# A recursive mixture of experts on one core: where TensorE reads the expert's number, and the order of the second products of a pair

### Which function is being tuned?

```python
for r in range(R):                       # R, E, TOPK = 4, 4, 2;  h = 256, F = 1024
    flat = cur.reshape(-1, h)
    logits = flat @ Wg[r] + bg[r]
    vals, idx = jax.lax.top_k(logits, TOPK)
    w = jax.nn.softmax(vals, axis=-1)
    cw = jnp.sum(jax.nn.one_hot(idx, E, dtype=flat.dtype) * w[..., None], axis=1)
    hmid = jax.nn.gelu(jnp.einsum('nh,ehf->enf', flat, W1) + b1[:, None, :])
    y = jnp.einsum('enf,efh->enh', hmid, W2) + b2[:, None, :]
    out = jnp.einsum('ne,enh->nh', cw, y)
    cur = cur + out.reshape(b, s, h)
```

### Which lines change?

In `down` the loop over the two tiles of a pair moves inside the loops over slices of the weights. In `phase` the expert's number of a pair is read in its second piece, and those of the four single tiles are read in the last pieces of the last four pairs.

```diff
             def down(u, p, q, e):
                 n = q * PIECES + p
                 pe.wait_ge(lo_ok, n + 3)
-                for v in range(windows_of(u)):
-                    if p == 0:
-                        pe.wait_ge(y_ok, q + 1 + v)
-                    for c in range(PIECE_F):
-                        at = WIN * (windows_of(u) * c + v)
-                        for part, gs in ((0, g_hi), (0, g_lo), (1, g_hi)):
-                            mm = pe.matmul(ps[:, y_bank(u, v), 0:D], gs[:, p % 2, at:at + WIN],
-                                           w2[part][:, ds(e, 1), PIECE_F * p + c, :].rearrange("p o d -> p (o d)"),
-                                           start=(p == 0 and c == 0 and part == 0 and gs is g_hi),
-                                           stop=(p == PIECES - 1 and c == PIECE_F - 1 and part == 1))
+                for c in range(PIECE_F):
+                    for part in range(2):
+                        w_f = w2[part][:, ds(e, 1), PIECE_F * p + c, :].rearrange("p o d -> p (o d)")
+                        for v in range(windows_of(u)):
+                            if p == 0 and c == 0 and part == 0:
+                                pe.wait_ge(y_ok, q + 1 + v)
+                            at = WIN * (windows_of(u) * c + v)
+                            for gs in (g_hi, g_lo)[:2 - part]:
+                                mm = pe.matmul(ps[:, y_bank(u, v), 0:D], gs[:, p % 2, at:at + WIN], w_f,
+                                               start=(p == 0 and c == 0 and part == 0 and gs is g_hi),
+                                               stop=(p == PIECES - 1 and c == PIECE_F - 1 and part == 1))
                 mm.then_inc(y_mult, 1)

             def phase(ph, grp, rnd):
                 ex, other = ph + 1, 1 - grp
-                e = expert(entry_of(grp, 0))
+                alone = []
                 for u in range(UNITS):
                     q, s = ph * UNITS + u, u % 2
                     for p in range(PIECES):
...
-                        hidden(u, p, ph, e)
-                        if p == 0 and u == 0 and not is_at(q, 0):
-                            e_before = expert(entry_of(grp, 0) - 1)
+                        hidden(u, p, ph, e if u >= PAIRED else None)
+                        if p == 0 and u == 0:
+                            e_before = None if is_at(q, 0) else expert(entry_of(grp, 0) - 1)
+                        if p == 1 and u < PAIRED:
+                            e = expert(entry_of(grp, u))
+                        if p == PIECES - 1 and PAIRED - (UNITS - PAIRED) <= u < PAIRED:
+                            alone.append(expert(entry_of(grp, PAIRED + len(alone))))
...
-                        if p == 2:
-                            e_next = expert(entry_of(grp, u + 1)) if u + 1 < UNITS else None
-                    e_before, e = e, e_next
+                    e_before, e = e, alone[u + 1 - PAIRED] if PAIRED <= u + 1 < UNITS else None
```

### What did one profiled run look like?

One profiled execution on the slowest core, in us unless ns is written; L12 is line 12 of the kernel. 1 busy time (PEld: TensorE's weight loads), 2 busy tenths in 40 slices (PEclk: granted clock), 3 DMA queues, 4 the chain that ended last, 5 costly groups with the idle time before them and its releaser, 6 DMA issues. The chain is left out here.

```text
span 2342.2 us, 48778 instructions
## 1 busy us (share of the span) xinstructions
PE 1985.2 (85%) x15564; PEld 1774.0 (76%) x15565; DVE 1463.3 (62%) x3350; ACT 1020.9 (44%) x2249; POOL 763.5 (33%) x586
## 2 busy tenths in 40 slices
PE   3048892299999998999999999999978895899898
PEld 2045482299999998999998999999965663789754
DVE  8985786157675774775765757757738775453322
ACT  1023363155555554555554555555543441453232
POOL 7001100404435523634453255246025000236133
PEclk9998995599999999999999999999989997899999
DMA  3003631212323322323232233233231000015232
GB/s 78 4 2 129 168 128 75 63 37 75 84 66 89 82 58 75 92 60 80 76 85 68 64 89 82 59 80 89 83 110 38 1 1 1 5 26 196 102 117 81
DMA packets 166152, 169.82 MB, mean 73 GB/s; under 512 B 72476, under 2 KB 149124, under 8 KB 164636
## 3 DMA queue, kind: packets, MB, share of 16 engines
q1 hardware_dynamic: 87260, 113.08, 15.6%
q0 software_dynamic: 78656, 53.66, 9.8%
HBM read 91.56 MB, written 75.65 MB: 71 GB/s over the span
## 5 line engine op out<-in xcount | busy, mean ns | idle before, releaser
L1215 PE MATMUL mo_ps<-mo_x_part,mo_staged 128*128 128x256 f32 x3840 | 497.8, 279 | 16.5 <-issue 9.0
L1331 ACT ACTIVATE mo_g<-mo_ps,mo_bias 128x256 f32<-128x256 f32 (+1 forms) x896 | 348.6, 440 | 313.3 <-PE mo_ps L1215 169.3
L1215 PEld LDWEIGHTS mo_ps<-mo_x_part,mo_staged 128*128 128x128 f32 x3840 | 466.9, 189 | 21.0 <-issue 14.3
L1241 PE MATMUL mo_ps<-mo_w_hi,mo_g_hi 128*128 x1536 | 451.6, 294 | 4.7 <-DVE mo_g_lo L1562 4.0
L1135 POOL DMA_INDIRECT mx_sorted<-h,mo_place x192 | 269.5, 1404 | 558.4 <-issue 451.4
L1241 PE MATMUL mo_ps<-mo_w_hi,mo_g_lo 128*128 x1536 | 434.2, 283 | 0.0
L1241 PE MATMUL mo_ps<-mo_w_lo,mo_g_hi 128*128 x1536 | 434.1, 283 | 0.0
L1339 ACT CAST mo_g_hi<-mo_g 128x512 fp32r<-128x512 f32 (+1 forms) x448 | 250.8, 560 | 284.4 <-PE mo_ps L1241 280.1
L1147 POOL DMA_INDIRECT mo_y_rows<-my_sorted,mo_place x168 | 253.4, 1508 | 282.6 <-issue 261.0
L1562 DVE TENSOR_TENSOR mo_g_lo<-mo_g,mo_g_hi 128x512 fp32r<-128x512 f32 (+1 forms) x448 | 272.4, 608 | 77.9 <-ACT mo_g_hi L1339 77.8
L1241 PEld LDWEIGHTS mo_ps<-mo_w_hi,mo_g_hi 128*128 128x128 f32 x1536 | 292.8, 191 | 9.2 <-issue 6.8
(11 more groups left out here) (413 smaller groups left out, 3479.8 us busy)
## 6 DMA issues: line engine op xcount, KB each, us to landing
mo_x<-mx_sorted SPq DMA_DIRECT2D x80, 256.0 KB, 3.2
my_sorted<-mo_y SPq DMA_DIRECT2D x80, 256.0 KB, 3.3
mo_w_lo<-in_mo_w_dram SPq DMA_DIRECT2D x4, 2048.0 KB, 18.0
mx_sorted<-la_zeros SPq DMA_DIRECT2D x2, 3072.0 KB, 15.2
x_sorted<-la_zeros SPq DMA_DIRECT2D x1, 4626.0 KB, 38.1
ex_x<-x_sorted SPq DMA_DIRECT2D x36, 128.5 KB, 2.2
h_sorted<-la_zeros SPq DMA_DIRECT2D x1, 4608.0 KB, 40.5
ex_h_rows<-h_sorted SPq DMA_DIRECT2D x36, 128.0 KB, 2.0
```

The lines of the kernel that those rows point to most:

```text
L1215: mm = pe.matmul(ps[:, HID + p % 2, PAIR * c:PAIR * c + PAIR], staged[:, p % 2, part, a, 128 * c:128 * c + 128], x_part[:, s, xs, a, :], s ...
L1241: mm = pe.matmul(ps[:, y_bank(u, v), 0:D], gs[:, p % 2, at:at + WIN], w2[part][:, ds(e, 1), PIECE_F * p + c, :].rearrange("p o d -> p (o d)"),
L1331: out = nc.scalar.activation(g[:, p % 2, width * c:width * c + width], ps[:, HID + p % 2, at + width * c:at + width * c + width], ACT.Gelu ...
```

### What were the times without the change?

| what | value |
|---|---|
| median time | 2343.01 us |
| profiled execution's own time / its span | 2344.04 / 2342.2 us |
| mean granted TensorE clock | 0.953 of full speed |
| TensorE matmul busy (PE) | 1985.2 us, 85% of the span |
| TensorE weight loads (PEld) | 1774.0 us, 76% |
| VectorE (DVE) busy | 1463.3 us, 62% |
| ScalarE (ACT) busy | 1020.9 us, 44% |
| GpSimd (POOL) busy | 763.5 us, 33% |

### Faster or slower?

New time over old: 0.9919, so faster.

The changed kernel takes 2325.09 us (median of 4, 2323.68 to 2327.42) against 2343.66 us before (median of 4, 2342.75 to 2347.82). The ratio is 0.9919, 95% interval 0.9906 to 0.9932: 18.6 us faster. The forecast was 2332 us, 2322 to 2341.

The account below looks back on a forecast made before the run. The prediction took TensorE to bound the kernel where the change acts, its remaining idle time mostly in single tiles. Its terms summed as 2343 - 13 + 2 = 2332 us, with 2322 to 2341 us in 8 of 10 cases.

Parts of the forecast that it names:

- the read and not the GELU makes the gaps: Before single tiles' first products, reading the next expert's number, not ScalarE's GELU, causes TensorE's 15.1 us idle in 21 gaps.
- removing these gaps gives 13 us: Moving the reads from single tiles into pairs gives back most of the 15.1 us idle, say 13 us.
- a little returns as waits on the GELU: In single tiles, a little of the 15.1 us returns as waits on the GELU, whose chain is nearly as long.
- the new order saves no work: Second products: the stationary operand still changes for each matmul, so their number and their 0.12 us stay.
- the earlier wait for the second tile's bank costs 2 us: In pairs' second products, the wait moves from seventh to third matmul, 0.48 us earlier; where VectorE has routing, adds 2 us.
- The large loss of 38 us: Eviction late in most of 80 pairs, 0.48 us each: 38 us less 13 gained, 2368 us; chance of slower 0.07.

### Why was the prediction right in direction and too small in size?

The main cause of the 18.6 us: TensorE no longer reads the next expert's number behind a single tile's transposes, in the third of the four pieces of each single tile that another one follows. Moving the reads alone, with the second products in their old order, gave 2322.4 us against 2344.3, 21.9 us. The new order of the second products took about 3 us of that back.

**That the read and not the GELU makes the gaps: right.** The trace put 11.3 of 15.1 us down to ScalarE's GELU. With the read moved by a few instructions inside the same piece, and no GELU touched, the kernel fell to 2329.8 us. With GpSimd's scatters of rows left out, no gap of the single tiles carried the GELU's name any more; all were called "issue". By the code the product waits for the GELU of two pieces earlier. In the gap looked at, that one had ended at 1062.15 us, before the transposes began at 1062.81; the GELU that ended at 1063.91 was one that the product does not need.

**That removing these gaps gives 13 us: the step that failed, a mis-sized term.** The 24 third pieces in which they lie, measured from first product to first product, fell from 65.1 to 43.7 us, 21.4 us. The prediction took the idle time listed for the matmuls, 15.1 us in 21 gaps. A matmul is listed as 0.28 us long though the next one follows after 0.12 us, so each gap is listed some 0.2 to 0.3 us short. The row of the weight loads had 21.0 us in 24 gaps and named no GELU; it was the one to use.

**A term put at nothing: the read at the start of a phase.** The change moves that read too, and the forecast has no term for it. In the trace the seven turns from one phase to the next took 3.4 us less (3.2 us less with the reads alone moved, 0.3 us less with only the order changed).

**That a little returns as waits on the GELU, its chain being nearly as long: wrong.** No wait of a single tile's first product was left, with the reads alone or with the whole change. The third pieces went to about 1.8 us. The GELU that the product needs had ended before the gap began; only the one that it does not need ends near the product's start.

**That the new order saves no work: right.** Matmuls and weight loads are as many and as long. The order alone, with the reads left in place, made the kernel slower: 2351.2 us against 2344.3, ratio 1.0027 (1.0017 to 1.0036).

**That the earlier wait for the second tile's bank costs 2 us: right in kind, somewhat small, and from a wrong row.** The 3.1 us in 9 times that the prediction read as today's price of this wait are waits for the split's low part (`mo_g_lo`), all of them in the last single tile of a phase, and they were 3.1 us after the change too. The waits on the eviction before stood in the row of the weight loads, 2.0 us in 6 times; they became 7.3 us in 15, and in the eighth pair of most phases they grew from 0.32 to 0.35 us to 0.80 to 0.82, by the 0.48 us that the prediction worked out. Later pieces gave part of it back. The mixture's span was 1251.4 us with the whole change and 1248.2 us with the reads alone, 3.2 us. With the old order put back in the first piece only, where the wait stands, it was 1248.5 us and the kernel took 2322.9 us. As forecast, the wait bites where VectorE has routing to compute first: one eviction ended at 1022.26 us while TensorE had stood since about 1021.7. The large loss of 38 us did not come, as most evictions are done in time: the eviction ended a wait of the weight loads 15 times, in the seventh to ninth pairs of a phase only.

**The sum.** Forecast -13 + 2 = -11 us; the trace shows -23.3 in single tiles (21.4 in the third pieces) and +3.5 in pairs, and the times -18.6. At 2325.1 us the time lay inside the range, 7 us under the forecast: that the reads give and the order takes was right, the gain of the gaps too small, and only about 1 us of that was made up by the order's cost being too small as well.

**What the prediction left out.** A read is not of one length. Among single tiles the 24 reads of the kernel before took 0.30 to 1.41 us, median 0.53, ten of them over 0.6; with the scatters left out (the rows of the first round used again) they took 0.30 to 0.40 us. Moving the reads was then worth 16.2 us instead of 21.9. So about seven tenths of the stall came from the place of the read and three tenths from the scatters beside it. The Trainium skill, "DMA: Bandwidth & Descriptors", section "Latency and other measured facts", has a floor of about 600 ns for a `tensor_load`, which is what the trace calls these reads (TENSOR_LOAD). The median read here took about half of that, 0.31 us, so this trace does not agree; the measurement decides.

Why the same read costs nothing in a pair also shows in the trace: in one pair it began at 1052.0 us, 0.1 us ahead of twelve second products, which lasted until 1053.6. Even reads of 1.0 to 1.5 us in the last pairs of the changed kernel left the pieces at 2.80 us. It is not so in every pair: with only the order changed, reads of 1.0 to 1.2 us in the tenth pair made six pieces 0.3 to 0.5 us longer. The Trainium skill, "Advanced Engine Details and Errata", section "Sequencer Loop", says that engine instructions are pushed into a queue for engine instructions and that the sequencer itself executes control instructions; the reads in pairs agree, as twelve matmuls ran on beside them. Behind a single tile's transposes nothing was queued, and 0.97 us of the 1.2 us from the start of the read to the next weight load were idle.

### What carries over to other kernels?

Read a register where work is queued ahead of the read, and not behind a wait that lets the queue run dry: there each read cost 0.6 us, and 0.9 with GpSimd's scatters running beside it (15.0 and 21.2 us in 24 places). To size the gaps of pipelined matmuls take the weight loads' waits or the distances between starts. Check in the code which instance an engine waits for before believing a name that merely ends near the gap. A loop order that saves no instruction can still move a wait forward; keep the order of waits, or give it up only for something measured.

### What did the runs show of the hardware?

A read of one number from SBUF into a TensorE register took 0.30 us at the shortest, and up to 1.41 us in the kernel before. With GpSimd's scatters left out, the slowest of the 24 reads among single tiles fell from 1.41 to 0.40 us. In pairs, beside GpSimd's gathers, which were left in, reads still took up to 0.89 us. Which shared part makes a read wait was not tried.

The moving operand addressed by a register, shared by two tiles, gave no faster matmuls: the second products followed one another after 0.12 us in both orders.
